# Expert tiles of the last feed-forward layer run inside the token loop of the mixer

### What is the reference?

```python
xn = _layernorm(x, axis=-1)
x = x + mixer(xn) + experts(xn)

# mixer, per branch: x, z = split(xn @ in_proj); x = silu(conv(x))
#   dt, B, C = x @ x_proj;  delta = softplus(dt @ dt_proj + bias)
def step(h, inp):
    dA_t, dBu_t, C_t = inp          # exp(delta*A), delta*u*B
    h = dA_t * h + dBu_t
    y = jnp.einsum('bdn,bn->bd', h, C_t)
    return (h, y)
#   y = (y1 - y2 + skip) * silu(z);  out = y @ out_proj

# experts
route = jax.nn.sigmoid(x @ Wr + br)
max_prob = jnp.max(route, axis=1, keepdims=True)
max_ind = jnp.argmax(route, axis=1)
for e in range(n_experts):          # 8 experts, 256 -> 1024 -> 256
    mask = (max_ind == e)[:, None].astype(x.dtype)
    y = jax.nn.gelu(x @ W1[e], approximate=False) @ W2[e]
    out = out + mask * y
out = out * max_prob
```

### What does the change do?

The block of expert tiles after the mixer is gone. In each tile of tokens (step `s` of 32) five expert tiles are put between the steps (four in the last). Their weights no longer lie in SBUF as a whole: ScalarE reads the expert's number, and issues the DMA of its two matrices (1 MB each) once the ones before are used. To make room, the transposed rows `xT` are stored to DRAM by tile of 512 tokens ahead of the mixer, and the mixer loads one tile of them at a time; the rest of that buffer holds the expert's weights and rows. All of the expert's results pass through the bank `b[7]`; ScalarE takes them all, and evaluates one half of the Gelu from PSUM and the other from SBUF. The output product is done in two halves of 128 columns. Some steps of the mixer move by one to make way.

```diff
+            for t in range(NL):       # before the mixer
+                sp.dma_start(S["xT"]...[:, :, t * LT:(t + 1) * LT], R["xT"][:, :, t * LT:(t + 1) * LT]).then_inc(sem["xT_kept"], 16)
...
+        # ScalarE
+            def load_w(m, w, dst, view):
+                cell = T["tile_expert"][0:1, m:m + 1] if isinstance(m, int) else T["tile_expert"][0:1, bass.ds(m, 1)]
+                e = act.value_load(cell, min_val=0, max_val=NE - 1)
+                act.dma_start(dst, D[w][bass.ds(e, 1), :, :].rearrange("a (k p) n -> p (a k) n", p=P)).then_inc(sem["ex_" + w], 16)
+            def take_turned(m):
+                act.wait_ge(sem["ex_turned_ps"], m + 1)
+                wait(act, sem["ex_up_ps"], 2 * m)
+                nc.scalar.activation(xsT, b[7][:, 0:DM], ACT.Copy).then_inc(sem["ex_xT"], 1)
+            def take_raw(m):
+                act.wait_ge(sem["ex_up_ps"], 2 * m + 1)
+                wait(act, sem["ex_down_ps"], 2 * m)
+                nc.scalar.activation(hT[:, 0:FH], b[7][:, :], ACT.Copy).then_inc(sem["ex_raw"], 1)
+            def gelus(m, more):
+                act.wait_ge(sem["ex_raw"], m + 1)
+                act.wait_ge(sem["ex_up_ps"], 2 * m + 2)
+                nc.scalar.activation(hT[:, FH:FE], b[7][:, :], ACT.Gelu)
+                nc.scalar.activation(hT[:, 0:FH], hT[:, 0:FH], ACT.Gelu).then_inc(sem["ex_gelu"], 1)
+                nc.scalar.preload_act_table_set("natural_log_exp_and_others")
+                if more:
+                    load_w1(m + 1)
+            def take_down(m, half, more=True):
+                act.wait_ge(sem["ex_down_ps"], 2 * m + half + 1)
+                if not half:
+                    wait(act, sem["ex_stored"], 16 * m)
+                nc.scalar.activation(o[:, half * P:(half + 1) * P], b[7][:, 0:P], ACT.Copy).then_inc(sem["ex_out"], 1)
+                if half and more:
+                    load_w2(m + 1)
...
+        # ScalarE, tile(l): between exps(l, s, 1) and exps(l, s, 2)
+                    if s in (0, 1) and has_last(l):
+                        take_down(m - 1, s)
...
+                    if s == 20:
+                        take_down(m + 2, 0)
...
+        # ScalarE, tile(l): after exps(l, s, 3)
+                    if s == 0:
+                        take_turned(m)
+                    if s == 2:
+                        take_raw(m)
+                    if s == 7:
+                        gelus(m, True)
+                    if s in (8, 9):
+                        take_down(m, s - 8)
+                    if s == 10:
+                        take_turned(m + 1)
+                    if s == 13:
+                        take_raw(m + 1)
+                    if s == 14:
+                        gelus(m + 1, True)
...
+                    if s == 19:
+                        gelus(m + 2, True)
+                    if s == 27:
+                        gelus(m + 3, has_next(l))
+                    if s == 31 and has_next(l):
+                        gelus(m + 4, True)
...
+        # TensorE
+            def turn_slots(m):
+                pe.wait_ge(sem["ex_x"], 16 * (m + 1))
+                for k in range(KM):
+                    mm = nc.tensor.transpose(b[7][:, k * P:(k + 1) * P], xs[:, k * P:(k + 1) * P], R["ident"][:, :])
+            def raise_slots(m, half):
...
+                for j in range(GE // 2):
+                    f = half * (GE // 2) + j
+                    for k in range(KM):
+                        mm = nc.tensor.matmul(b[7][:, j * P:(j + 1) * P], w1[:, k * FE + f * P:k * FE + (f + 1) * P], xsT[:, k * P:(k + 1) * P],
+                                              start=(k == 0), stop=(k == KM - 1))
+            def lower_slots(m, half):
...
+                for f in range(GE):
+                    mm = nc.tensor.matmul(b[7][:, 0:P], hT[:, f * P:(f + 1) * P], w2[:, f * DM + half * P:f * DM + (half + 1) * P], start=(f == 0), stop=(f == GE - 1))
...
+        # SyncE: xT by tile, slot rows in and out
+            def load_xt(l, late):
...
+                sp.dma_start(xt, S["xT"].rearrange("(k p) n -> p k n", p=P)[:, :, cols]).then_inc(sem["xt"], 16)
...
-def experts(nc, R, D, S, T):
...
-def expert_tiles(nc, R, D, S, w1, w2, tile_expert):
...
+def gather_outputs(nc, R, S, T):
...
-            second_mixer(nc, R, W, S, T)
-        experts(nc, R, D, S, T)
+            second_mixer(nc, R, D, W, S, T)
+        gather_outputs(nc, R, S, T)
```

More of the change, by code:

```diff
@@ L813 @@
 LB = LT // P
+PER = 5
 MIXER_LOADS = 10
@@ L862, in second_mixer, with carve, slot_rows @@
         LAST = NL - 1
+        xt = R["xT"][:, :, 0:LT]
+        def carve(k, first, n):
+            return R["xT"][:, k, LT + first:LT + first + n]
+        w1, hT = carve(0, 0, KM * FE), carve(0, KM * FE, FE)
+        xs, xsT = carve(0, KM * FE + FE, DM), carve(0, KM * FE + FE + DM, DM)
+        w2, o = carve(1, 0, GE * DM), carve(1, GE * DM, DM)
+        FH = FE // 2
+        def slot_rows(dram, m):
+            return dram[m * P:(m + 1) * P, :] if isinstance(m, int) else dram[bass.ds(m * P, P), :]
         def row_ring(t):
@@ L872, in tiles, with is_last @@
             tile(LAST)
+        def is_last(t):
+            return isinstance(t, int) and t == LAST
         def is_first(t):
@@ L906, in load_c, with load_slots, put_slots @@
                 sp.dma_start(Csb[:, s % CRING, :], c.to_broadcast([P, LT])).then_inc(sem[f"c{s % CRING}"], 16)
+            def load_xt(l, late):
+                if late and has_next(l):
+                    sp.wait_ge(sem["xg_ps"], GI * (l + 2))
+                elif is_first(l):
+                    sp.wait_ge(sem["xg_ps"], GI)
+                else:
+                    sp.wait_ge(sem["z_ps"], GI * l)
+                t = l if late else l + 1
+                cols = slice(t * LT, (t + 1) * LT) if isinstance(t, int) else bass.ds(t * LT, LT)
+                sp.dma_start(xt, S["xT"].rearrange("(k p) n -> p k n", p=P)[:, :, cols]).then_inc(sem["xt"], 16)
+            def load_slots(m):
+                wait(sp, sem["ex_turned_ps"], m)
+                sp.dma_start(xs, slot_rows(S["slot_x"], m)).then_inc(sem["ex_x"], 16)
+            def put_slots(m):
+                sp.wait_ge(sem["ex_out"], 2 * (m + 1))
+                sp.dma_start(slot_rows(S["slot_y"], m), o).then_inc(sem["ex_stored"], 16)
             store_c(0)
@@ L914, in _ @@
                 load_c(0, s)
+            for q in range(RING):
+                sp.wait_ge(sem[f"scattered{q}"], 16 * (NT // RING))
+            load_slots(0)
             def tile(l):
                 for s in range(SPT):
+                    if s == 0 and has_next(l):
+                        load_xt(l, False)
+                    if s == 8:
+                        load_xt(l, True)
+                    if s == 2:
+                        if has_last(l):
+                            put_slots(PER * l - 1)
+                        load_slots(PER * l + 1)
+                    if s == 11:
+                        put_slots(PER * l)
+                    if s == 12:
+                        load_slots(PER * l + 2)
+                    if s == 18:
+                        put_slots(PER * l + 1)
+                    if s == 19:
+                        load_slots(PER * l + 3)
+                    if s == 22 and has_next(l):
+                        load_slots(PER * l + 4)
+                    if s == 26:
+                        put_slots(PER * l + 2)
+                    if s == 30:
+                        put_slots(PER * l + 3)
+                    if s == 31 and has_next(l):
+                        load_slots(PER * (l + 1))
                     if s == 24 and has_next(l):
@@ L961, in convolve @@
                 wait(pe, sem["hist"], t)
-                wait(pe, sem["x_added"], 2 * (t - 1))
                 if not is_first(t):
-                    pe.wait_ge(sem["conv"], GI * t + g)
+                    m = PER * (t - 1) + 1
+                    if g == 0:
+                        pe.wait_ge(sem["ex_raw"], m + 1)
+                    elif g == 1:
+                        pe.wait_ge(sem["ex_gelu"], m + 1)
+                    else:
+                        pe.wait_ge(sem["ex_out"], 2 * m + g - 1)
                 for k in range(TAPS):
@@ L971, in low_rank @@
                 pe.wait_ge(sem["xin"], GI * (t + 1))
-                wait(pe, sem["x_added"], 2 * (t - 1))
-                wait(pe, sem["dt_abs"], 2 * GI * t)
+                if not is_first(t):
+                    pe.wait_ge(sem["ex_raw"], PER * (t - 1) + 3)
                 for g in range(GI):
@@ L980, in project_dt @@
                 if br:
-                    wait(pe, sem["z_in"], GI * t)
+                    pe.wait_ge(sem["ex_raw"], PER * t + 1)
                     wait(pe, sem["dt_abs"], GI * (2 * t + br) + g)
@@ L991, in project_z @@
                 pe.wait_ge(sem["dt_abs"], min(2 * GI * (t + 1) + g + 1, 2 * GI * NL) if isinstance(t, int) else 2 * GI * (t + 1) + g + 1)
-                wait(pe, sem["x_added"], 2 * t)
+                pe.wait_ge(sem["ex_xT"], PER * t + 4)
```

(124 more changed lines are left out.)

169 lines of the change are left out of this document (64 added, 105 removed).

### What does the profiler show before the change?

The page is one execution under the profiler, slowest core; times in us unless marked ns, Lnnn a source line. Parts: engine busy times, 40 slices in busy tenths (PEclk is TensorE's granted clock), DMA queues, the critical chain, the costliest instruction groups (busy, mean ns, idle before and its releaser), DMA issues. The chain is left out here.

```text
span 3472.1 us, 41341 instructions
## 1 busy us (share of the span) xinstructions
PE 2536.1 (73%) x12806; PEld 1874.5 (54%) x12807; DVE 2882.7 (83%) x3553; ACT 1536.7 (44%) x2751; POOL 1713.8 (49%) x893
## 2 busy tenths in 40 slices
PE   4889899898986566675775766666766756658994
PEld 3666666666663344544544544444544445447993
DVE  6888898888872799999999999999999999942222
ACT  3444444444431555545555454455455554421110
POOL 3333333333322576666667766766766777630003
PEclk9999999999998776786785886877867867668997
DMA  2000000000004211111111111011111111123113
GB/s 95 4 5 5 5 3 5 5 5 5 5 5 143 75 37 36 38 34 37 36 36 37 36 35 37 34 35 38 36 36 35 34 36 37 40 101 133 36 35 110
DMA packets 94347, 133.57 MB, mean 38 GB/s; under 512 B 12688, under 2 KB 56336, under 8 KB 94256
## 3 DMA queue, kind: packets, MB, share of 16 engines
q1 hardware_dynamic: 80688, 107.38, 10.1%
q10 hardware_dynamic: 10496, 16.78, 1.4%
q0 software_dynamic: 3072, 8.39, 0.8%
HBM read 107.61 MB, written 23.33 MB: 38 GB/s over the span
## 5 line engine op out<-in xcount | busy, mean ns | idle before, releaser
L1275 DVE TENSOR_TENSOR_SCAN m_H<-m_bank,m_carry,m_H 128x512 f32<-128x512 f32 x1024 | 1229.4, 1256 | 24.9 <-ACT m_bank L1173 24.7
L1345 POOL TENSOR_TENSOR m_H<-m_H,m_Csb 128x2048 f32<-128x2048 f32 x256 | 1158.2, 4524 | 24.4 <-POOL m_carry L1342 8.2
L1173 ACT ACTIVATE m_bank<-m_delta,m_A 128x512 f32<-128x512 f32 x1024 | 704.1, 691 | 873.3 <-DVE m_H L1275 870.0
L1032 PE MATMUL m_bank<-r_ident,m_H 128*128 128x128 f32 x4096 | 719.3, 350 | 262.8 <-POOL m_H L1345 224.7
L1032 PEld LDWEIGHTS m_bank<-r_ident,m_H 128*128 128x128 f32 x4096 | 650.8, 185 | 404.7 <-POOL m_H L1345 285.9
L1266 DVE TENSOR_TENSOR m_H<-m_bank,m_du 128x2048 f32<-128x2048 f32 x256 | 578.8, 2261 | 22.2 <-POOL m_du L1334 9.3
L1342 POOL TENSOR_TENSOR m_carry<-m_H,r_ones 128x4 f32<-128x4 f32 x256 | 80.8, 316 | 589.6 <-DVE m_H L1275 589.5
L1024 PE MATMUL m_bank<-m_stack,m_pick 96*128 96x512 bf16 x256 | 119.9, 468 | 301.6 <-DVE m_H L1266 295.0
L642 DVE SCALAR_TENSOR_TENSOR cv<-f_xp,f_conv_w,cv 128x128 f32<-128x128 f32 x576 | 250.0, 500 | 1.1
L1024 PEld LDWEIGHTS m_bank<-m_stack,m_pick 96*128 96x128 bf16 x256 | 26.6, 104 | 359.7 <-DVE m_H L1266 348.2
L1685 POOL DMA_INDIRECT e_back<-slot_y,s_slot_i x32 | 31.4, 982 | 359.2 <-PEq L1677 349.7
(11 more groups left out here) (258 smaller groups left out, 4289.7 us busy)
## 6 DMA issues: line engine op xcount, KB each, us to landing
m_Csb<-c_rows SPq DMA_DIRECT2D x256, 256.0 KB, 3.2
e_w<-in_w ACTq DMA_DIRECT2D x16, 1024.0 KB, 13.6
slot_x<-t_zeros SPq DMA_DIRECT2D x1, 4992.0 KB, 16.9
r_xT<-slot_x SPq DMA_DIRECT2D x39, 128.0 KB, 2.0
slot_y<-r_xT SPq DMA_DIRECT2D x39, 128.0 KB, 1.7
r_x<-in_u SPq DMA_DIRECT2D x1, 4096.0 KB, 15.4
normed<-xn SPq DMA_DIRECT2D x32, 128.0 KB, 1.7
m_H<-normed SPq DMA_DIRECT2D x32, 128.0 KB, 2.1
```

Of the source, the lines that this page charges most:

```text
L1032: mm = nc.tensor.matmul(b[j][:, g * P:(g + 1) * P], H[:, s % WORK, g, j * P:(j + 1) * P], R["ident"][:, :], start=(s == 0 and g == 0), sto ...
L1173: nc.scalar.activation(b[5 + g % 2][:, :], delta[:, br, g, :], ACT.Exp, scale=A[:, br, g, n:n + 1]).then_inc(sem["dA"], 1)
L1275: nc.vector.tensor_tensor_scan(h, b[5 + g % 2][:, :], h, carry[:, s, g:g + 1], ALU.mult, ALU.add).then_inc(sem["scan"], 1)
L1345: nc.gpsimd.tensor_tensor(H[:, s % WORK, :, :], H[:, s % WORK, :, :], repeat(Csb[:, s % CRING, :], GI), ALU.mult).then_inc(sem["P"], 1)
```

### How fast was the old version?

| what | value |
| --- | --- |
| median of three executions | 3472.43 us (3469.24 to 3475.85) |
| the profiled execution's own time | 3473.8 us |
| its span in the trace | 3472.1 us |
| TensorE busy | 2536.1 us (73%) |
| VectorE busy | 2882.7 us (83%) |
| ScalarE busy | 1536.7 us (44%) |
| GpSimd busy | 1713.8 us (49%) |
| mean granted TensorE clock | 0.824 of full speed |

### Faster or slower?

Change in run time: -7.8%.

The change took the kernel from 3471.3 us (median of the runs of before beside it) to 3200.0 us (median of four, 3197.86 to 3203.12): 0.9218 of the time of before, with a 95% interval of 0.9202 to 0.9234, so 271 us less. The forecast was 3255 us, with a range of 3185 to 3335.

The account below looks back on a forecast made before the run. The prediction took VectorE to set the mixer's pace, with room on TensorE and ScalarE for the expert tiles. Its sum was 3472 - 325 + 98 + 10 = 3255 us, with a range of 3185 to 3335 us.

Parts of the forecast that it names:

- Removed: 325 us between the last addition and the first gather.: Between the mixer's last addition (3100.5 us) and the first gather (3425.6 us): 325 us go, the load of the weights included.
- VectorE sets the pace, nothing is added to it, TensorE and ScalarE have room.: In the mixer: VectorE busy 393.69 of 400 us, TensorE 263.79, ScalarE 198.59; the expert tiles add nothing on VectorE.
- TensorE's share goes to nearly nine tenths, and the clock should rise with it.: TensorE in the mixer: some 8 us an expert tile, 40 us in a token tile of about 235, up from two thirds.
- 8 us an expert tile: TensorE's work for one expert tile: about 7.2 us at full clock, some 8 us with the output product split.
- 2.5 us an expert tile on ScalarE, 98 us.: ScalarE in the mixer: Gelu block, waits, register read and weight issue cost 2.5 us for each of 39 expert tiles.
- a Gelu block of 3.8 us in a gap of about 3: ScalarE between scans: two table loads and two activations take 3.8 us, a gap holds about 3, so 0.7 us cost.
- The part set on top of it: ScalarE around the Gelu block: extra for waiting on TensorE's second half, register read, weight issue and copies' waits, within 2.5 us.
- Ten us ahead of the mixer.: Ahead of the mixer: the store of 4 MB of transposed rows and the first loads add perhaps 10 us.
- The other side, five handovers of 1.8 us each in every expert tile.: TensorE-to-ScalarE handovers hold the scans 1.8 us each, 195 in all, 351 us, time about 3500; chance of slower 0.04.

### Why was the prediction right, and where its sum was off?

**The main cause.** The expert tiles' stage of their own, with the load of 16 MB of weights ahead of it, stood on the path to the end: from the last scan to the end of the kernel it was 401.1 us, and with that stage gone it is 77.7 us, 323.4 us less. The same work now lies beside the scans, which keep VectorE busy for all but a few per cent of the loop, and lengthens the scan loop by only 50.2 us (1911.6 to 1961.8). With 2.5 us ahead of the loop that is the measured 271 us. With the expert work left out altogether the kernel took 0.9093 of before, against 0.9218 with it: the work of 39 expert tiles costs 0.0125 of 3471 us, 43 us, where its stage had cost 325.

**"Removed: 325 us between the last addition and the first gather."** Right; the gather now starts 2 us after the last addition.

**"VectorE sets the pace, nothing is added to it, TensorE and ScalarE have room."** Right. VectorE is busy for 1876 of the loop's 1962 us. With half of the expert matmuls left out the kernel became no faster (0.924 of before against 0.9218), and with one half product more in each token tile it became no slower (0.9207), so TensorE's amount of work does not bind.

**"TensorE's share goes to nearly nine tenths, and the clock should rise with it."** The clock rose, from 0.75 to 0.88 in the loop. The share did not: it is 73% (1431.6 of 1961.8 us). The forecast's own figures, 264 of 400 us and 40 of 235, make 0.83. The step that failed is that 8 us an expert tile were added to the old busy time as if the old matmuls kept their length; the transposes that add the states up fell from 349 to 302 ns each and from 713 to 575 us of busy time in all, and the net increase was 4.2 us a tile, though the experts' matmuls by themselves took 9.6. The Trainium skill, in "TensorE: Matmul & The Clock Gate" (HAM oscillation), tells of matmuls that run cold after idle gaps; the trace agrees in part. After the change the low-rank product took 5.34 us at a granted clock of 0.68 behind 2.94 us of idle time, and 3.64 us at 1.00 behind 0.78 us once a half product had been put ahead of it. The idle time just ahead does not settle it alone: with Relu in place of Gelu the same 2.94 us were followed by 3.65 us in two of five token tiles, and in the kernel before the product took 6.3 to 6.5 us behind only 1.3 to 1.5 us. What else decides is not shown.

**"2.5 us an expert tile on ScalarE, 98 us."** This is the term that was mis-sized: the loop grew by 50.2 us, 1.3 us an expert tile, and its waits by 43.4 us. The first part, a Gelu block of 3.8 us in a gap of about 3, so 0.7 us over, held at two of the five places of a token tile, where the scans wait 0.66 us as a rule; at two others they hardly wait, and the four together make 15.5 us (the fifth stands at the jump to the next token tile). The part set on top of it, 1.8 us for TensorE's second half product, the register read, the weight issue and the copies' waits, did not come in this form. The issue of the next weights runs while the Gelu block still computes, and where it does not (behind the second half of the output product, with 0.3 to 1.3 us of idle time as a rule) it mostly fits into the gap. What the forecast had in no place: the waits where ScalarE takes the mixer's own products, which grew from 2.7 to 25.8 us. Of these, 13 us come with the moved steps and the rows by tile alone; the rest came with the expert tiles, with which the mixer shares the PSUM bank. So the forecast came out inside its range with this term at about twice its size, which makes 48 of the 55 us by which it was too high, and with part of the cost in another place.

**"Ten us ahead of the mixer."** It was 2.5 us.

**The other side, five handovers of 1.8 us each in every expert tile.** It did not come: all places where ScalarE takes a product together make 25.8 us of waiting for VectorE, not 351.

**The waits do not add up one by one.** With Relu in place of Gelu, and so without the table loads, the 15.5 us of waits behind the Gelu blocks were gone and the time stayed (0.921). Part of them had hidden a wait for the convolution behind them, which came out; the larger part came back at the jump to the head of the loop, where VectorE's waits rose from 20.8 to 35.2 us. With the weights also loaded only once, so without the weight stream, they were 12.1 us, and the time 0.9142.

From its branch to its next instruction ScalarE's jump took 0.2 us before the change, and the same with the expert work left out; 2.4 to 2.6 us with the expert tiles but their weights loaded once; and 5.7 to 6.5 us after the change. With Relu it took 6.1 to 6.7 us and was followed by a second pause of 2.5 to 3.2 us, which no other kernel has. The five second pauses make 14.4 us, as much as the waits at the head grew by. By this count, an estimate from the pauses, it was mainly the second pause that gave the gain back; no run took it away alone, and why it stands in that kernel only is open.

The trace has a packet of 8 KB on a queue of instructions in each of the long jumps, which ends 0.8 to 1.5 us before ScalarE goes on, and none in the jumps of 0.2 us. It begins 0.9 to 1.1 us after the branch with the weights loaded once, and 4.0 to 5.0 us after it in the whole change and with Relu alone. The Trainium skill says in "Runtime: NRT & Kernel Launch" (Instruction fetch mechanics) that a jump to code outside the fetched window forces a fetch by DMA before the engine goes on; the trace agrees with these packets. That the stream makes the fetch come later is shown by the runs without it; by what means it does so is not.

**Open.** Which of the moved steps costs the 10 us was not tried. Filling TensorE's idle time ahead of the low-rank product took that step's waits from 11.6 to 2.5 us, but the time did not move beyond the interval (0.9207): 3.4 us came up at two convolutions that took 5.5 and 5.6 us, and the rest in smaller amounts at other steps.

### What carries over to other kernels?

A stage that uses only an engine that another stage leaves half idle can be worth most of its length when it is put beside that stage: here 323 us were taken out and 53 given back. Price the guests by what the gaps of the engine that feeds the pacemaker can hold, and price the matmuls of the host anew, since a busier TensorE may run them at a higher clock. And before taking out a wait that the profile shows, ask which wait lies behind it, and look afterwards at what came up in its place: removing the table loads alone gave nothing, while a second pause came up at the head of ScalarE's loop, and removing them together with the weight stream gave 26 us.

### What did the runs show of the hardware?

- Half of the expert matmuls taken away let the granted clock in the loop fall from 0.88 to 0.82, and the kernel got no faster. One half product more, ahead of the low-rank product, brought that product from 5.34 us at a granted clock of 0.68 to 3.64 us at 1.00.
- A DMA issue on ScalarE's queue, with its register read ahead of it, ran ahead of ScalarE's arithmetic: it stands behind two activations and a table load in the program and was issued at 2260.38 us, while the second activation ran and before the table load began at 2260.84.
- A switch of the activation table took 1.28 us and no more: the next activation began at 2259.71, 0.02 us after the load that began at 2258.41 was over.
- The jump to the head of the loop took ScalarE 0.2 us before the change, 2.4 to 2.6 us with the expert tiles in the loop and no weight stream, and 5.7 to 6.5 us with the stream. VectorE's took 3.3 to 3.7 us before, 3.6 to 3.8 us with the expert tiles and no stream, and 4.1 to 5.2 us with it.
